# Part of the query projections inside the in-chunk stage of a gated delta-rule layer

**Trace summary.** One profiled execution on the slowest core, in us unless ns is written; L12 is line 12 of the kernel. 1 busy time (PEld: TensorE's weight loads), 2 busy tenths in 40 slices (PEclk: granted clock), 3 DMA queues, 4 the chain that ended last, 5 costly groups with the idle time before them and its releaser, 6 DMA issues.

```text
span 1336.5 us, 25764 instructions
## 1 busy us (share of the span) xinstructions
PE 1168.0 (87%) x8142; PEld 539.6 (40%) x8142; DVE 838.4 (63%) x1560; ACT 474.6 (36%) x1032; POOL 507.7 (38%) x655
## 2 busy tenths in 40 slices
PE   6799999999999949999999999766993088999978
PEld 3333333333333324444444644444441045555544
DVE  5465666666666510345454453498999967888886
ACT  1154454555455411112222234411210044555531
POOL 1277777777777600000000000155001055777620
PEclk9899999999999969999999799999997589999989
DMA  5488888888888740300000222088528243434401
GB/s 190 150 256 258 253 274 266 257 256 255 274 265 257 224 189 0 126 0 1 0 0 0 103 53 79 7 184 191 140 79 196 40 123 65 81 72 80 81 12 69
DMA packets 210899, 180.78 MB, mean 135 GB/s; under 512 B 146080, under 2 KB 171936, under 8 KB 210819
## 3 DMA queue, kind: packets, MB, share of 16 engines
q1 hardware_dynamic: 183650, 92.96, 25.4%
q0 software_dynamic: 25920, 84.96, 20.6%
q10 hardware_dynamic: 1248, 1.91, 0.4%
HBM read 150.50 MB, written 29.27 MB: 135 GB/s over the span
## 4 chain that ended last, share of the span: by engine, by line
PE 65%; DVE 14%; DMA 10%; issue 6%; POOL 2%; ACT 2%; DVEq 1%; SPq 0%; ACTq 0%; POOLq 0%
PE psum L709 13%; PE psum L778 8%; PE psum L783 8%; DMA arena<-P_scratch,arena 5%; PE psum L801 5%; DVE arena L1280 5%; PE psum L931 4%; PE psum L900 4%; PE psum L948 4%; PE psum L722 3%; PE psum L917 3%; PE psum L755 3%; PE psum L992 3%; PE psum L685 3%; DVE accT L1282 2%
## 5 line engine op out<-in xcount | busy, mean ns | idle before, releaser
L401 POOL DMA_INDIRECT arena<-P_scratch,arena x324 | 308.4, 952 | 112.1 <-issue 83.8
L709 PE MATMUL psum<-arena 128*128 128x512 f32 x648 | 308.5, 615 | 21.4 <-DVE arena L1079 14.5
L1079 DVE TENSOR_TENSOR arena<-psum,arena 128x512 f32<-128x512 f32 x324 | 214.8, 687 | 95.5 <-DMA arena<-P_scratch,arena 48.2
L488 ACT ACTIVATE arena<-arena 128x512 f32<-128x512 f32 x324 | 201.8, 630 | 199.0 <-DVE arena L1079 195.2
L709 PEld LDWEIGHTS psum<-arena 128*128 128x128 f32 x648 | 113.8, 190 | 218.5 <-DVE arena L1079 114.6
L410 POOL TENSOR_TENSOR arena<-arena,fixed 128x256 f32<-128x256 f32 x20 | 14.6, 731 | 396.5 <-DMA arena<-GW_scratch 334.4
L801 PE MATMUL psum<-arena,hT 128*128 128x512 f32 x320 | 142.1, 601 | 1.8 <-ACT arena L594 1.8
L778 PE MATMUL psum<-arena 128*128 128x512 f32 x240 | 108.0, 593 | 0.6 <-ACT arena L507 0.6
L900 PE MATMUL psum<-accT,arena 64*32 64x256 f32 x1280 | 55.5, 398 | 60.0 <-DVEq L1307 58.3
L783 PE MATMUL psum<-arena,hT 128*128 128x512 f32 x240 | 107.9, 592 | 0.0
L422 POOL TENSOR_TENSOR arena<-accT,arena 128x512 f32<-128x512 f32 x79 | 82.3, 1042 | 44.6 <-DVEq L1307 42.9
(11 more groups left out here) (204 smaller groups left out, 1481.4 us busy)
## 6 DMA issues: line engine op xcount, KB each, us to landing
arena<-ea_T SPq DMA_DIRECT2D x27, 768.0 KB, 6.1
arena<-P_scratch,arena POOLq DMA_INDIRECT x324, 3.8
KV_scratch<-arena SPq DMA_DIRECT2D x20, 256.0 KB, 2.5
L_scratch<-arena SPq DMA_DIRECT2D x20, 256.0 KB, 3.7
A_scratch<-arena SPq DMA_DIRECT2D x20, 256.0 KB, 4.8
arena<-KV_scratch SPq DMA_DIRECT2D x80, 64.0 KB, 1.9
accT<-X_scratch SPq DMA_DIRECT2D x80, 64.0 KB, 2.0
accT<-A_scratch SPq DMA_DIRECT2D x80, 64.0 KB, 2.2
```

Of the source, the lines that this page charges most:

```text
L401: nc.gpsimd.indirect_dma_start(pg[:, k % PGN, :], None, P_dram, bass.IndirectOffsetOnAxis(ap=srci[:, k:k + 1], axis=0)).then_inc(landed[k ...
L488: nc.scalar.activation(rl[:, k % RLN, :], pg[:, k % PGN, :], ACT.Relu).then_inc(S["relu_ok"], 1)
L709: nc.tensor.matmul(psum[:, k % RB, :], ea[:, k // LAST % 2, (k % LAST) * TP:(k % LAST + 1) * TP], a["w1e"], start=True, stop=True).then_in ...
L1079: nc.vector.tensor_tensor(pg[:, slot, :], psum[:, k % RB, :], pg[:, slot, :], ALU.add)\
```

**Old kernel.**

- median of 3 runs (lowest to highest): 1343.25 us (1338.39 to 1343.76)
- the profiled execution: time, span: 1338.46 us, 1336.5 us
- mean granted TensorE clock: 0.950
- busy: PE, DVE, ACT, POOL: 87%, 63%, 36%, 38% of the span

**Task.**

```python
q = _l2norm(_silu(h @ Wq).reshape(Bs, Ls, H, DK))
k = _l2norm(_silu(h @ Wk).reshape(Bs, Ls, H, DK))
v = _silu(h @ Wv).reshape(Bs, Ls, H, DV)
def step(S, x):
    S = S * jnp.exp(gt)[..., None, None]
    kv = jnp.einsum('bhk,ebhkv->ebhv', kt, S)
    delta = (vt[None] - kv) * bt[..., None]
    S = S + kt[None, :, :, :, None] * delta[..., None, :]
    ot = jnp.einsum('bhk,ebhkv->ebhv', qt * scale, S)
```

**Patch.** The first five query tiles are projected, normed and transposed in front of the stage as before; the sixth is projected there, and its norm comes later. The other four are projected between chunks 1 to 12, one product of four at a time; their Silu, Square and head sums follow chunks 4, 7, 10 and 13. The reciprocal roots for tiles 5 to 9 come at chunks 13 to 15, the normalisation behind chunks 15 to 19 and the transposes behind chunks 17, 19, 21, 23 and 25. Two key tiles instead of one are transposed beside each early query projection. The products and the weights of a chunk now share one PSUM bank of three, so TensorE waits for VectorE three chunks back, and one semaphore stands for both. The pairs for the stores move from the space of the query weights to that of the key weights, and so the exponentials behind the stage wait for the last stores.

```diff
+EARLY = 5
+LATER = {4 + 3 * k: EARLY + 1 + k for k in range(4)}
+LATE_ROOT = 13
-        lt2, at2 = ([take(f["wq"], 1024 * k + 512 * q, 512) for q in range(2)] for k in range(2))
+        lt2, at2 = ([take(f["wk"], 1024 * k + 512 * q, 512) for q in range(2)] for k in range(2))
+        NORMS = (norms[:, 0], norms[:, 1, 0:EARLY], norms[:, 1, EARLY:TT])
...
-                    pool.wait_ge(S["w_mm"], c - 1)
+                    pool.wait_ge(S["kk_mm"], c - 1)
...
+            RING, VRING, DECAYS, KWB = (0, 1, 2, 4), (5, 6, 0, 1), (0, 1, 2, 4, 3), (2, 4, 3)
+            def proj_bank(m_):
+                return RING[m_ % 4] if m_ < TT + EARLY else 6 + m_ % 2
+            def transpose_bank(m_):
+                return 5 if m_ >= TT + EARLY else (5, 3)[m_ % 2]
...
-            for t in range(TT):
+            for t in range(EARLY):
                 silu(1, t)
-                transposed(0, t)
+                transposed(0, 2 * t)
+                transposed(0, 2 * t + 1)
             roots(1)
-            for t in range(TT):
+            silu(1, EARLY)
+            for t in range(EARLY):
                 transposed(1, t)
             for c in range(NC):
                 decay(c)
+                if c in LATER:
+                    silu(1, LATER[c])
+                if c == LATE_ROOT + 2:
+                    roots(2)
+                n = c - LATE_ROOT - 5
+                if n >= 0 and n % 2 == 0 and n // 2 < TT - EARLY:
+                    transposed(1, EARLY + n // 2)
+            for q in range(2):
+                act.wait_ge(S[f"lt_st{q}"], 16 * NC // 4)
+                act.wait_ge(S[f"at_st{q}"], 16 * NC // 4)
...
-                pe.wait_ge(S["kqT_ok"], TT + c // 4 + 1)
-                if c >= 2:
-                    pe.wait_ge(S["kk_rd"], c - 1)
+                pe.wait_ge(S["kqT_ok"], TT + EARLY if c == 2 else TT + c // 4 + 1)
+                if c >= 3:
+                    pe.wait_ge(S["at_ok"], c - 2)
...
-                        m = nc.tensor.matmul(psum[at_:at_ + 32, (2, 4)[c % 2], hh * 64:hh * 64 + 64], kqT[part, 1, c, hp, :], kqT[part, :, c, hp, :],
+                        nc.tensor.matmul(psum[at_:at_ + 32, KWB[c % 3], hh * 64:hh * 64 + 64], kqT[part, 1, c, hp, :], kqT[part, :, c, hp, :],
...
-                m.then_inc(S["kk_mm"], 1)
                 pe.wait_ge(S["wd_ok"], c + 1)
-                if c >= 2:
-                    pe.wait_ge(S["at_ok"], c - 1)
-                nc.tensor.matmul(psum[:, (3, 7)[c % 2], 0:128], f["bd"], wd[c % 2].rearrange("p e i -> p (e i)"), start=True, stop=True,
-                                 skip_group_check=True).then_inc(S["w_mm"], 1)
+                nc.tensor.matmul(psum[:, KWB[c % 3], 128:256], f["bd"], wd[c % 2].rearrange("p e i -> p (e i)"), start=True, stop=True,
+                                 skip_group_check=True).then_inc(S["kk_mm"], 1)
+            def query_part(t, k):
+                m = nc.tensor.matmul(psum[:, proj_bank(TT + t), :], hT[:, k, t * 128:(t + 1) * 128], proj["wq"][:, k, :],
+                                     start=(k == 0), stop=(k == KC - 1), skip_group_check=True)
+                if k == KC - 1:
+                    m.then_inc(S["z_mm"], 1)
...
-            for t in range(TT):
+            for t in range(EARLY):
                 project(TT + t, t, "wq")
-                transpose_tile(0, t)
-            for t in range(TT):
+                for u in (2 * t, 2 * t + 1):
+                    if u == 1:
+                        pe.wait_ge(S["ab_pre"], 3)
+                    transpose_tile(0, u)
+            for k in range(KC):
+                query_part(EARLY, k)
+            for t in range(EARLY):
                 transpose_tile(1, t)
...
-            pe.wait_ge(S["z_ok"], 2 * TT)
+            pe.wait_ge(S["z_ok"], TT + EARLY)
             for c in range(NC):
                 system(c)
+                for n in range((c - 1) * 4 // 3, c * 4 // 3) if 1 <= c <= 12 else ():
+                    t = EARLY + 1 + n // KC
+                    if n % KC == 0 and t >= EARLY + 2:
+                        pe.wait_ge(S["z_ok"], TT + t - 1)
+                    query_part(t, n % KC)
+                n = c - LATE_ROOT - 4
+                if n >= 0 and n % 2 == 0 and n // 2 < TT - EARLY:
+                    transpose_tile(1, EARLY + n // 2)
...
-            for q in range(2):
-                for t in range(TT):
+            for part, (q, tiles_) in enumerate(((0, range(TT)), (1, range(EARLY)))):
+                for t in tiles_:
                     head_sums(q, t)
-                norms_in(q)
-                for t in range(TT):
+                norms_in(part)
+                norms_out(part)
+                for t in tiles_:
                     normalise_heads(q, t)
+            head_sums(1, EARLY)
             weighted_decay(0)
             for c in range(NC):
                 system(c)
+                if c in LATER:
+                    head_sums(1, LATER[c])
+                if c == LATE_ROOT:
+                    norms_in(2)
+                if c == LATE_ROOT + 2:
+                    norms_out(2)
+                if 0 <= c - LATE_ROOT - 2 < TT - EARLY:
+                    normalise_heads(1, EARLY + c - LATE_ROOT - 2)
             attention(NC - 1)
```

More of the change, by code:

```diff
@@ L232, in build @@
             "sm_mm", "ab_pre", "ab_ok", "gw_ok", "gw_in", "v_st0", "v_st1", "wo_ok",
-            "dec_mm", "dec_ok", "rg_ok", "wd_ok", "kk_mm", "w_mm", "kk_rd", "at1_ok", "d_mm", "e_ok", "eb_ok", "lt_ok", "at_ok", "lt_st0", "lt_st1", "at_st0", "at_st1",
+            "dec_mm", "dec_ok", "rg_ok", "wd_ok", "kk_mm", "kk_rd", "at1_ok", "d_mm", "e_ok", "eb_ok", "lt_ok", "at_ok", "lt_st0", "lt_st1", "at_st0", "at_st1",
             "l_in0", "l_in1", "x_ok", "x_st", "x_in0", "x_in1", "kv_in0", "kv_in1", "a_in0", "a_in1", "kqs", "q_sum", "wgam_ok", *(f"{x}{hh}" for x in ("ks_mm", "qs_ok", "r_ok", "u_mm", "u_ok", "up_ok", "su_mm", "sd_ok", "s_ok", "o_mm") for hh in range(2)),
@@ L535, in routing_exp @@
                 nc.scalar.activation(rt["y"], rt["ax"], ACT.Exp, scale=-1.0).then_inc(S["ab_ok"], 1)
-            RING, VRING, DECAYS = (0, 1, 2, 4), (5, 6, 0, 1), (0, 1, 2, 4, 3)
+            RING, VRING, DECAYS, KWB = (0, 1, 2, 4), (5, 6, 0, 1), (0, 1, 2, 4, 3), (2, 4, 3)
[3 more added lines that the diff above has]
+                return 5 if m_ >= TT + EARLY else (5, 3)[m_ % 2]
             def silu(q, t):
@@ L542, in silu @@
                 tile = ht[:, t, :] if q else kq[:, 0, t, :]
-                nc.scalar.activation(tile, psum[:, RING[m_ % 4], :], ACT.Silu).then_inc(S["z_ok"], 1)
+                nc.scalar.activation(tile, psum[:, proj_bank(m_), :], ACT.Silu).then_inc(S["z_ok"], 1)
                 if m_ >= 2:
@@ L547, in silu, with roots @@
                 nc.scalar.activation(sq[t % 2], tile, ACT.Square).then_inc(S["sq_ok"], 1)
-            def roots(q):
-                act.wait_ge(S["ln_mv"], 2 * NT + q + 1)
-                nc.scalar.activation(norms[:, q], norms[:, q], ACT.Sqrt).then_inc(S["ln_std"], 1)
+            def roots(part):
+                act.wait_ge(S["ln_mv"], 2 * NT + part + 1)
+                nc.scalar.activation(NORMS[part], NORMS[part], ACT.Sqrt).then_inc(S["ln_std"], 1)
             def transposed(q, t):
@@ L555, in transposed @@
                 act.wait_ge(S["kqT_mm"], m_ + 1)
-                if q and t == 0:
+                if q:
                     act.wait_ge(S["kt_st"], 16 * TT)
-                nc.scalar.activation(kqT[:, 1 - q, 4 * t:4 * t + 4], psum[:, 5 + m_ % 2, :].rearrange("p (h c i) -> p c h i", h=4, c=4),
+                nc.scalar.activation(kqT[:, 1 - q, 4 * t:4 * t + 4], psum[:, transpose_bank(m_), :].rearrange("p (h c i) -> p c h i", h=4, c=4),
                                      ACT.Copy).then_inc(S["kqT_ok"], 1)
@@ L800, in project @@
                 for k in range(KC):
-                    m = nc.tensor.matmul(psum[:, VRING[n % 4] if n >= 0 else RING[m_ % 4], :], hT[:, k, t * 128:(t + 1) * 128], proj[w][:, k, :],
+                    m = nc.tensor.matmul(psum[:, VRING[n % 4] if n >= 0 else proj_bank(m_), :], hT[:, k, t * 128:(t + 1) * 128], proj[w][:, k, :],
                                          start=(k == 0), stop=(k == KC - 1))
@@ L814, in transpose_tile @@
                 if m_ >= 2:
-                    pe.wait_ge(S["kqT_ok"], m_ - 1)
+                    pe.wait_ge(S["kqT_ok"], m_ if m_ >= TT + EARLY else m_ - 1)
                 for hp in range(4):
                     if q:
-                        m = nc.tensor.transpose(psum[:, 5 + m_ % 2, hp * 128:(hp + 1) * 128], ht[:, t, hp * 128:(hp + 1) * 128], ident[:, :])
+                        m = nc.tensor.transpose(psum[:, transpose_bank(m_), hp * 128:(hp + 1) * 128], ht[:, t, hp * 128:(hp + 1) * 128], ident[:, :])
                     for h2 in range(0 if q else 2):
                         at_ = (2 * (hp % 2) + h2) * 128 + hp // 2 * 64
```

(37 more changed lines are left out.)

**Forecast.** The prediction took TensorE to bound the front, and inside the stage VectorE at first, then DMA and stores. A 19 us earlier start less 10 us of stage growth saves 9 us, giving 1334 us, range 1325 to 1343.

**Outcome.** Change in run time: -1.2%.

The changed kernel takes 1324.18 us (median of 4 runs, 1322.01 to 1325.96) against 1342.28 us before (four runs by now). The ratio with its 95% interval is 0.9875, 0.9854 to 0.9895: 16.8 us less, between 14.1 and 19.6; the two medians alone lie 18.1 us apart.

What follows compares the result with a forecast made beforehand.

Steps and rivals of the forecast that it cites:

- Together the stage starts about 19 us earlier: In front of the in-chunk stage: four projections gone, 14.6 us, and half the transpose tail, 4.3 us, start it about 19 us earlier.
- my 8.6 us: End of the front: ten tiles take 8.6 us from first query transposes to the Exp table load; five leaving saves half.
- grows by about 10 us: In-chunk stage: early-chunk losses and added VectorE work, less 5 us given back, lengthen it by about 10 us.
- 12 x 0.9 = 11 us lost: First twelve chunks: TensorE with the moved projections needs 2.6 us a chunk against VectorE's 1.7 us, losing 11 us.
- About 4.4 us: Behind chunk 13: five normalisations and the small steps add about 4.4 us to VectorE.
- I give back 5 us: Inside the stage: smaller DMA stalls from slower-starting stores, the third bank and a busier TensorE return 5 us.
- I named TensorE: Early chunks: TensorE sets the pace at 2.6 us a chunk; head sums and table loads mostly hide in that.
- The other side: Before the next decays: ScalarE's Silu, Square and table loads, with the square-root switch, add some 18 us; slower had chance 0.10.
- 9 fell short of 16.8: Whole kernel: the forecast saving was 9 us, from a 19 us earlier start less 10 us of stage growth.

**Why the direction was right and the size wrong.**

**Main cause.** The change makes the kernel 16.8 us faster because the in-chunk stage begins 23.4 us earlier, while the work moved into it, and waits for stores, make the stage only 9.4 us longer (80.2 to 89.6 us in the traces). These make 14.0 us; the rest is taken up at the end of this section. With all the moved work left out of the stage the front (first key product to first decay product) was just as short, 72.3 us, and the kernel took 1319.18 us, so putting that work between the chunks costs some 5 us by the medians (7 by the two ratios, 6.2 of stage in the traces). The deeper PSUM ring isn't the cause: put into the old kernel alone it gave 0.2%.

**The step that failed: "Together the stage starts about 19 us earlier".** I counted four projections of 3.64 us (14.6 us) and half of the transpose tail (4.3 us), and let the sixth tile keep its projection in front, at full price: idle time of TensorE stood in the sum at nothing, without a reason. It measured 23.4 us. In the kernel before TensorE stands idle for 3.87 us between the last key transpose and the first query transpose, because the query tiles must first be squared, summed, rooted and scaled. The change puts the sixth projection, 3.70 us, exactly there, so five projections leave TensorE's path and not four. A run in which the tenth tile alone was projected in this place, and nothing inside the stage, had 0.91 us of the 3.87 left; its front was 5.2 us and the whole kernel 6.6 us shorter, with the ring and the key transposes as in the changed kernel. TensorE's rows then give the 23.4 us: 14.6 for four projections, 3.9 for the idle time, 3.7 for query transposes (7.75 to 4.0 us; my 8.6 us had counted 0.8 of other work), 0.8 for key transposes, which take 9.5 us two tiles at a time and took 10.3 one by one, and 0.5 in the first key projection, where the granted TensorE clock, part of the time at its full and part at its half level, was 0.70 in the mean before and 0.80 after, and which the change doesn't touch.

**The stage: "grows by about 10 us".** Right in its sum, 9.4 us, with smaller parts, so the closeness is luck: losses put too high and a return put too high cancel. "12 x 0.9 = 11 us lost" in the early chunks measured 7.2 us. "About 4.4 us" behind chunk 13 measured 3.8 us over chunks 12 to 20; there VectorE was busy 18.80 of 19.82 us, 4.1 us more than before, and neither the table loads nor the products changed it (20.0 us in the run without the loads, 19.8 with a quarter of the products). "I give back 5 us" was too much: chunks 20 to 36 became 1.7 us shorter.

**What holds the early chunks.** I named TensorE, with the switches of table and the head sums mostly hidden behind it. The runs showed two causes of like size that nearly add, and a smaller third. Without the switches the first 12 chunks took 26.3 us instead of 29.2, with a quarter of the products 26.1, and with both edits 23.8, against 22.0 before the change. The 1.8 us that are left are about the price of three head sums, 2.0 us, on a VectorE that was then busy without a gap. Over the whole stage the edits give 1.7 and 2.3 us singly and 5.3 us together, because singly 1.3 and 1.5 us came back in chunks 20 to 36; each of these is one trace.

**The other side: the switches on top, 18 us, end at 1352.** They cost 1.7 us of the stage, and 3.0 where the products were cut to a quarter (87.3 to 84.3 us). ScalarE has room (4.6 to 7.0 busy of 10 us in the windows from 840 to 880), and VectorE waited only 2.7 us longer for decays with them than without (9.4 against 6.7 us). The Trainium skill, ScalarE: Activation LUTs, section "What ACT_TABLE_LOAD costs", gives about 1283 ns for one load; the 1.28 us in this trace agree. With a drain of about 1380 ns it makes a switch about 2.66 us; here the drain doesn't show, since a Silu started 1.31 us after the exponential in front of its load ended (846.38 to 847.69). The section "Table sets: the hidden batching unit" of that page of the Trainium skill asks to batch calls by set; this change does the opposite, and the run without the switches prices that.

**The rest.** The corrected front and the measured stage make 14.0 us; the profiles differ by 16.6. The 2.7 us between lie behind the stage, where the change adds only a wait of five exponentials for the last stores. That part lasted 390.7 to 393.4 us over the eight traces of this study; the two ends are the kernels after and before, and the other versions of the changed kernel took 392.1 to 393.1. I don't put it down to the change, and what makes it stays open. Of the 7.8 us by which 9 fell short of 16.8, the start explains 4.4 and the stage 0.6; with 14.0 us alone the kernel would have ended inside the range.

The Trainium skill, Perfetto Trace Analysis, section "Optimization Strategy", says that where the most-contended engine changes over time, interleaving the regimes may help. The trace agrees: TensorE set the pace in front, VectorE and the stores in the stage, where TensorE was busy 6.87 of 10 us (870 to 880 us, before the change).

**What to carry to other kernels.**

Before pricing a move, look for idle time of the pacing engine at the edge of the stage that is left: what is moved there, and not between the other stage's steps, is nearly free: the sixth tile's projection, 3.70 us, filled 3.87 us of idle time here. Work slipped into a stage can cost far less than the sum of its own times (14.6 us of TensorE, some 7 of VectorE and five pairs of table loads cost about 6 us of stage). But the part on the engine that is full there was paid nearly in full (4.1 us more of VectorE work, 3.8 us more time in chunks 12 to 20). And what one cause costs early can come back later in the stage when it is taken away, as 1.3 us did here, so take the causes away together as well as singly and look at each stretch.

**What the runs showed of the hardware that was not expected.**

That a switch of table in front of a needed exponential, twice 1.28 us, four times with a Silu and once with a root, costs the stage only 1.7 us in all (3.0 with a quarter of the products) was not expected. Nor was it that VectorE's waits for its stores of the attention matrices would be longer, 9.6 us against 5.4, in the run in which nothing was moved into the stage; why is open.
